# Graph layers on one core: rows through an HBM scratch in place of TensorE transposes

**Profile.** The page is one execution under the profiler, slowest core; times in us unless marked ns, Lnnn a source line. Parts: engine busy times, 40 slices in busy tenths (PEclk is TensorE's granted clock), DMA queues, the critical chain, the costliest instruction groups (busy, mean ns, idle before and its releaser), DMA issues. The chain is left out here.

```text
span 620.9 us, 12973 instructions
## 1 busy us (share of the span) xinstructions
PE 588.0 (95%) x4200; PEld 556.1 (90%) x4200; DVE 510.7 (82%) x1907; ACT 430.0 (69%) x1253; POOL 332.3 (54%) x424
## 2 busy tenths in 40 slices
PE   5989999999999999999999999999999999999754
PEld 4979999999999999999999999999999999988643
DVE  3478988898898888988988989889888898898841
ACT  2467767777777777777777777777777777777442
POOL 2554655665556656655566566555565665343222
PEclk9999999999999999999999999999999999999976
DMA  7211112110121211101111111011221110011100
GB/s 229 86 44 43 44 43 61 60 51 30 42 61 61 61 61 60 51 29 44 60 61 61 61 60 50 28 45 60 61 61 61 59 35 25 20 35 44 34 18 34
DMA packets 24767, 33.10 MB, mean 53 GB/s; under 512 B 2806, under 2 KB 15484, under 8 KB 24700
## 3 DMA queue, kind: packets, MB, share of 16 engines
q1 hardware_dynamic: 24700, 32.27, 16.7%
HBM read 23.87 MB, written 8.39 MB: 52 GB/s over the span
## 5 line engine op out<-in xcount | busy, mean ns | idle before, releaser
L73 PE MATMUL psum<-w_hi,h_hi 128*128 128x258 f32 (+2 forms) x512 | 165.6, 339 | 4.6 <-DVE w_lo L1012 2.5
L73 PE MATMUL psum<-w_lo,h_hi 128*128 128x258 f32 (+2 forms) x512 | 158.8, 328 | 0.0
L73 PE MATMUL psum<-w_hi,h_lo 128*128 128x258 f32 (+2 forms) x512 | 107.9, 335 | 0.0
L73 PEld LDWEIGHTS psum<-w_hi,h_hi 128*128 128x128 f32 x512 | 97.9, 191 | 11.1 <-DVE w_lo L1012 2.7
L73 PEld LDWEIGHTS psum<-w_lo,h_hi 128*128 128x128 f32 x512 | 98.2, 192 | 5.5
L424 POOL TENSOR_TENSOR rstd<-vareps,minus_half 128x2 f32<-128x2 f32 x32 | 22.1, 692 | 104.5 <-DVE vareps L1117 99.5
L73 PEld LDWEIGHTS psum<-w_hi,h_lo 128*128 128x128 f32 x512 | 75.7, 191 | 1.3
L479 POOL TENSOR_TENSOR y<-scaled,x 128x512 f32<-128x512 f32 x32 | 40.9, 1279 | 60.7 <-ACT scaled L658 60.7
L465 POOL TENSOR_TENSOR xb<-x,value_bias 128x512 f32<-128x512 f32 x32 | 41.0, 1281 | 46.8 <-DVE x L1185 41.8
L1258 DVE CUSTOM_DVE_ANT_0 alpha<-exp,adj 128x128 f32<-128x128 f32 x64 | 39.3, 648 | 22.6 <-ACT exp L664 22.6
L554 ACT ACTIVATE hop_upper<-psum 128x512 fp32r<-128x512 f32 x32 | 19.2, 599 | 43.3 <-PE psum L732 43.3
(11 more groups left out here) (158 smaller groups left out, 1899.9 us busy)
## 6 DMA issues: line engine op xcount, KB each, us to landing
x<-x_in SPq DMA_DIRECT2D x32, 256.0 KB, 3.5
adjT<-adjT_in SPq DMA_DIRECT2D x64, 128.0 KB, 2.2
y_out<-y SPq DMA_DIRECT2D x32, 256.0 KB, 2.4
adj<-adj_in SPq DMA_DIRECT2D x32, 128.0 KB, 2.1
w_all<-weights_in SPq DMA_DIRECT2D x1, 770.0 KB, 7.6
w_all<-weights_in SPq DMA_DIRECT2D x1, 640.0 KB, 7.2
w_setup<-setup_in SPq DMA_DIRECT2D x1, 517.0 KB, 5.6
w_setup<-setup_in SPq DMA_DIRECT2D x1, 514.0 KB, 4.5
```

The source lines that it names most:

```text
L73: last = pe.matmul(out, a, b, start=(start and n == 0), stop=(stop and n == len(steps) - 1))
```

**Timings so far.**

| | before |
|---|---|
| median of three runs | 622.38 us |
| the profiled execution: its own time, and span in the trace | 622.63 us, 620.9 us |
| TensorE matmul busy | 588.0 us, 95% |
| VectorE busy | 510.7 us, 82% |
| ScalarE busy | 430.0 us, 69% |
| GpSimd busy | 332.3 us, 54% |
| matmuls | 4200 |
| transfers from issue to landing | 2.1 to 3.5 us for adj, adjT, y and x |

**Task.**

```python
h = relu(layernorm(x)); x = x + L0(h, adj)   # adj * exp(q k^T), normalised, times value
h = relu(layernorm(x)); x = x + L1(h, adj)
    sj = Xw @ aw[:d, 0];  si = Xw @ aw[d:, 0]
    e = leaky_relu(sj[:, None, :] + si[:, :, None] + ab)
    alpha = A * exp(e);  transition = alpha / (sum(alpha, -1) + 1e-12)
    # H = X Wk0 + T X Wk1 + T T X Wk2 + biases, relu
h = relu(layernorm(x)); x = x + L2(h, adj)
    e = leaky_relu(Wh1 + Wh2^T);  attention = softmax(where(adj > 0.5, e, -9e15), axis=1)
    # elu(attention @ Wh)
h = relu(layernorm(x)); x = x + L3(h, adj)
    w = sum((q k^T) / 8 * adj, -1);  w = softmax(w, axis=nodes)
    # w * v
```

**Change tried.** Layer 1's sj, layer 2's Wh1 and layer 3's w of the first 30 pairs go from SBUF to a scratch in HBM (a put of 128 partitions with two numbers each) and come back to all 128 partitions (a get of 1 KB for each partition); both are issued by SyncE, six transfers more per pair. The last two pairs still use TensorE. Layer 3's softmax runs on all partitions at once, with the column's own exponential beside it, so its transpose back is gone for all pairs. Alpha and its sum are made by scalar_tensor_tensor (STT) in place of tensor_tensor_reduce, and epsilon is added in an operation of its own. The output is scaled straight into y. The PSUM banks are dealt out anew, each engine's order within a step is another one, and the first 11 and the last steps have orders of their own, written out. The first lines that follow are new functions, wh1 and w3 have puts and gets like those of sj; removed lines stand where they answer to new ones.

```diff
-STAGES = 9
+STEADY_FROM, STEADY_TO = 11, 28
+ROWS_BY_PE = 30
...
+        sj_scratch = nc.dram_tensor("sj_scratch", (2, N * G), F32, kind="Internal").ap()
+        wh1_scratch = nc.dram_tensor("wh1_scratch", (2, N * G), F32, kind="Internal").ap()
+        w3_scratch = nc.dram_tensor("w3_scratch", (2, N * G), F32, kind="Internal").ap()
+        sj_rows, wh1_rows, w3_rows = (sb(n, 2, N * G) for n in ("sj_rows", "wh1_rows", "w3_rows"))
...
+        def row_by_graph(turned, fetched, p, s):
+
+            if ROWS_BY_PE <= p:
+                return turned.rearrange("p (j n) -> p j n", j=G)
+            return fetched[:, s].rearrange("p (n j) -> p j n", j=G)
...
+            def do_sj_put(p):
+                s = p % 2
+                sync.wait_ge(s_hop2_cols, p + 1)
+                last = sync.dma_start(sj_scratch[s].rearrange("(n j) -> n j", j=G), hop2_cols[:, s, 1])
+                last.then_inc(s_sj_put[s], 16)
+
+            def do_sj_get(p):
+                s = p % 2
+                sync.wait_ge(s_sj_put[s], landed(p))
+                last = sync.dma_start(sj_rows[:, s], sj_scratch[s].partition_broadcast(P))
+                last.then_inc(s_sj_get[s], 16)
...
+            for k in range(STEADY_FROM, STEADY_TO):
+                do_load_x(k)
+                do_w3_put(k - 8)
+                do_load_adj1(k - 4)
+                do_wh1_put(k - 6)
+                do_load_adjT2(k - 6)
+                do_store(k - 9)
+                do_w3_get(k - 8)
+                do_load_adjT0(k - 3)
+                do_wh1_get(k - 6)
+                do_sj_put(k - 4)
+                do_sj_get(k - 4)
...
+            def do_out(p):
+                s = p % 2
+                pool.wait_ge(s_scaled3, p + 1)
+                last = pool.tensor_tensor(y[:, s], y[:, s], x3[:, s], ALU.add)
+                last.then_inc(s_out, 1)
...
+            def do_leaky1(p, free=None, count=0):
+                s = p % 2
+                if p < 30:
+                    act.wait_ge(s_sj_get[s], landed(p))
+                if p >= 30:
+                    act.wait_ge(s_sjrow, p - 29)
+                if free is not None:
+                    act.wait_ge(free, count)
+                row = row_by_graph(sjrow, sj_rows, p, s)
+                for j in range(G):
+                    last = act.activation(leaky1[:, s, j], row[:, j], ACT.Prelu, bias=hop2_cols[:, s, 0, j:j + 1], alpha=SLOPE)
+                last.then_inc(s_leaky1, 1)
...
+            def do_exp3(p):
+                s = p % 2
+                act.wait_ge(s_max3, p + 1)
+                row = row_by_graph(w3row, w3_rows, p, s)
+                for j in range(G):
+                    last = act.activation(exp3[:, s, j], row[:, j], ACT.Exp, bias=negmax3[:, s, j:j + 1], accum_out=sum3[:, s, j:j + 1])
+                last.then_inc(s_exp3, 1)
+
+            def do_expcol3(p):
+                s = p % 2
+                for j in range(G):
+                    last = act.activation(expcol3[:, s, j:j + 1], w3[:, s, j:j + 1], ACT.Exp, bias=negmax3[:, s, j:j + 1])
+                last.then_inc(s_expcol3, 1)
+
+            def do_scaled3(p):
+                s = p % 2
+                if p >= 2:
+                    act.wait_ge(s_store[s], landed(p - 2))
+                act.wait_ge(s_soft3, p + 1)
+                for j in range(G):
+                    last = act.activation(y[:, s, j], vqk_sb[:, s, j, 0:D], ACT.Identity, scale=w3col_sb[:, s, j:j + 1])
+                last.then_inc(s_scaled3, 1)
...
+            def do_sjrow(p, free=None, count=0):
+                s = p % 2
+                if free is not None:
+                    pe.wait_ge(free, count)
+                for j in range(G):
+                    last = pe.transpose(sjrow[:, N * j:N * (j + 1)], hop2_cols[:, s, 1, j:j + 1].broadcast_to([N, P]), ident[:, :])
+                last.then_inc(s_sjrow, 1)
...
+            def do_w3row(p):
+                s = p % 2
+                pe.wait_ge(s_w3, p + 1)
+                for j in range(G):
+                    last = pe.transpose(w3row[:, N * j:N * (j + 1)], w3[:, s, j:j + 1].broadcast_to([N, P]), ident[:, :])
+                last.then_inc(s_w3row, 1)
...
+            for k in range(STEADY_FROM, STEADY_TO):
+                do_score0(k - 3, s_x1, k - 3)
+                do_v2_hi(k - 7)
+                do_v2_lo(k - 7)
+                do_val0_lo(k - 2)
+                do_hop10_hi(k - 5)
+                do_turn0_0(k - 1)
+                do_turn0_1(k - 1)
+                do_turn1_0(k - 4)
+                do_turn1_1(k - 4)
+                do_transT(k - 5)
+                do_hop10_lo(k - 5)
+                do_hop1_t(k - 5)
+                do_hop2_hi(k - 4)
+                do_hop2_lo(k - 4)
+                do_turn3_0(k - 7)
+                do_turn3_1(k - 7)
+                do_hop0_t(k - 5)
+                do_mix0(k - 3)
+                do_vqk_hi(k - 7, s_hop2_rest, k - 3)
+                do_vqk_lo(k - 7)
+                do_keyq_hi(k - 2)
+                do_keyq_lo(k - 2)
+                do_mixh(k - 6)
+                do_adjk(k - 7)
+                do_val0_hi(k - 1)
...
-                    pe.wait_ge(s_w3, p + 1)
-                    pe.wait_ge(s_val0_out, upto(p + 7))
-                    last = pe.transpose(w3row, w3[:, s], ident[:, :])
-                    last.then_inc(s_w3row, 1)
...
-                    pe.wait_ge(s_soft3, before)
-                    last = pe.transpose(w3col, soft3[:, s], ident[0:G, 0:G])
-                    last.then_inc(s_w3col, 1)
...
-                    for j in range(G):
-                        last = vec.tensor_tensor_reduce(alpha[:, s, j], exp1[:, s, j], adj1[:, s, j], 1.0, ROWSUM_EPS, ALU.mult, ALU.add,
-                                                        accum_out=rowsum1[:, s, j:j + 1])
-                    last.then_inc(s_alpha, 1)
...
+            def do_alpha(p):
+                s = p % 2
+                vec.wait_ge(s_load_adj1[s], landed(p))
+                vec.wait_ge(s_exp1, p + 1)
+                for j in range(G):
+                    last = vec.scalar_tensor_tensor(alpha[:, s, j], exp1[:, s, j], 1.0, adj1[:, s, j], ALU.mult, ALU.mult,
+                                                    accum_out=rowsum1[:, s, j:j + 1])
+                last.then_inc(s_alpha, 1)
+
+            def do_rowsum1e(p):
+                s = p % 2
+                vec.wait_ge(s_alpha, p + 1)
+                last = vec.tensor_scalar(rowsum1e[:, s], rowsum1[:, s], ROWSUM_EPS, None, ALU.add)
+                last.then_inc(s_rowsum1e, 1)
+
+            def do_rowinv1(p):
+                s = p % 2
+                vec.wait_ge(s_rowsum1e, p + 1)
+                last = vec.reciprocal(rowinv1[:, s], rowsum1e[:, s])
+                last.then_inc(s_rowinv1, 1)
...
+            def do_z2(p):
+                s = p % 2
+                if p < 30:
+                    vec.wait_ge(s_wh1_get[s], landed(p))
+                vec.wait_ge(s_penalty, p + 1)
+                if p >= 30:
+                    vec.wait_ge(s_wh1row, p - 29)
+                row = row_by_graph(wh1row, wh1_rows, p, s)
+                for j in range(G):
+                    last = vec.scalar_tensor_tensor(z2[:, s, j], row[:, j], cols2[:, s, 1, j:j + 1], penalty[:, s, j], ALU.add, ALU.add)
+                last.then_inc(s_z2, 1)
...
+            def do_max3(p, free=None, count=0):
+                s = p % 2
+                if p < 30:
+                    vec.wait_ge(s_w3_get[s], landed(p))
+                if p >= 30:
+                    vec.wait_ge(s_w3row, p - 29)
+                if free is not None:
+                    vec.wait_ge(free, count)
+                last = vec.tensor_reduce(negmax3[:, s], row_by_graph(w3row, w3_rows, p, s), AX.X, ALU.max, negate=True)
+                last.then_inc(s_max3, 1)
+
+            def do_soft3(p):
+                s = p % 2
+                vec.wait_ge(s_suminv3, p + 1)
+                vec.wait_ge(s_expcol3, p + 1)
+                last = vec.tensor_tensor(w3col_sb[:, s], expcol3[:, s], suminv3[:, s], ALU.mult)
+                last.then_inc(s_soft3, 1)
```

More of the change, by code:

```diff
@@ L28, with landed @@
 S_COLS = 1031
[L31 to L62, removed]
+def landed(p):
+    return 16 * (p // 2) + 16
 def accumulate(pe, out, terms, start=False, stop=False):
@@ L262, in graph_layers_kernel @@
         s_dots2 = sem("dots2")
+        s_wh1_put = [sem(f"wh1_put_{i}") for i in range(2)]
+        s_wh1_get = [sem(f"wh1_get_{i}") for i in range(2)]
         s_wh1row = sem("wh1row")
@@ L290, in graph_layers_kernel @@
         s_w3 = sem("w3")
+        s_w3_put = [sem(f"w3_put_{i}") for i in range(2)]
+        s_w3_get = [sem(f"w3_get_{i}") for i in range(2)]
         s_w3row = sem("w3row")
@@ L334, in load_weights2 @@
                 load_w(WH, W_COLS, s_load_w2)
[L336 to L374, removed]
@@ new lines, in do_h0, with do_keyq_out @@
+            def do_h0(p):
+                s = p % 2
+                act.wait_ge(s_lo0, p + 1)
```

(246 more changed lines are left out.)

2911 lines of the change are left out of this document (2215 added, 696 removed).

**Effect.** Run time went up by 22.6%.

The kernel takes 765.19 us (757.85 to 769.86, four runs) against 621.75 us before on the same chip: the ratio is 1.2265, 95% interval 1.2167 to 1.2362. The slowest of the four, 769.86 us, counts as a slow execution and is left out of the ratio. The profiled execution's span is 765.4 us. TensorE has 180 matmuls fewer and yet is busy longer (626.9 us in place of 588.0), and it idles for 138 us.

The account below looks back on a forecast made before the run. The prediction took TensorE as the bound in the middle of the kernel. From 622.4 us it took 37.5 for transposes, added 4 for new waits and took 6 at the ends: about 583 us, range 569 to 600 us.

Parts of the forecast that it names:

- The trip takes about 5 us and should hide: Scratch put and get in sequence, about 5 us, hidden in the steady part behind at least half a pair of TensorE's work.
- late puts that hold back loads: Strongest way to no gain: on SyncE's one queue, each pair waits over 1.2 us for rows; then about 626 us.
- TensorE loses 37.5 us: Transposes taken off TensorE's list: 40.1 us together, less some 2.6 us kept for the last two pairs.
- the 40 us of the sum: Four kinds of transposes on TensorE: attention rows 12.2 us twice, layer 3's weights 8.7 and 7.0 us, together 40.1 us.
- The ends give 6 us: Ends of the kernel, ordered apart: TensorE busy only 6.28 of the last 16 us, so 6 us less.
- Alpha was priced right: VectorE: alpha at 648 ns becomes an STT of 335 ns; 64 save about 20 us, epsilon gives back perhaps 5.

**Why the prediction was wrong.**

**The main cause.** The change costs 143 us, 138 of them because of the trip through HBM: with all puts and gets left out, and the rest of the change kept, the kernel took 626.7 us in place of 765.2. The trip closes rings through lists that run in order. One turn in the trace: layer 3's w is put and lands 4.1 us later; the get waits for that, and the load of adjT that stands behind the get in SyncE's list lands 4.9 us after its own issue; GpSimd, in its order, does that adjT's product before layer 3's normalisation, on which TensorE's next products and the next w depend. That turn takes 21.5 us, and a step of the pipeline 21.4 us, where TensorE's own work fills 17.3. What holds the load back in the list is more than that one landing: SyncE spends most of the 4.1 us on other transfers, one of which waits for its own data, and stands only 0.55 us for the put.

**What the loss is made of.** In a row, each with less taken out and the first four from a single run each: no trip 626.7 us; the same transfers with nobody waiting for them 658.3; rows waited for by the layers, but gets not waiting for puts and adjT loaded ahead in the steady steps 682.1; adjT back behind the gets 721.7; gets waiting for their puts 765.2 (the median of four runs, which lie within 12 us). So traffic alone is 32 us, being waited for 24 (a little more, as adjT was moved ahead in the same run), the place of one load in SyncE's list 40, and the landing of the puts 43. The pieces depend on each other: moving the load ahead by itself, with all waits kept, won only 17 us (747.9), as another ring, of layer 2's rows with 8.6 us of put and get in it, holds at about 20 us.

They also lie in different places. The spans of the profiled executions differ by 140.5 us; 61 of these fall in fifteen steady steps, from the load of x of pair 12 to that of pair 27, 28 ahead of them and 52 behind. The first and the last steps have orders of their own. In the steady steps the load's place in the list costs 29 us, the traffic 23, the landing of the puts 7 and being waited for 2. Ahead of them and behind, the landing of the puts costs 39 us, being waited for 22, the load's place 10 and the traffic 9. There, in the kernel after from 512 us on, 25% of the chain of waits is the put and the get of layer 2's rows.

In TensorE's terms, with 4020 matmuls in both, the kernel after is 46 us longer busy than the one without a trip (626.9 and 580.8) and 94 us longer idle (138.5 and 44.1): with gaps in its work its granted clock was 0.91 between 300 and 400 us, and 1.00 in the kernel without a trip. Puts and gets issued from another engine's list than SyncE's were not tried.

**"The trip takes about 5 us and should hide": this step failed.** It was priced from transfers that land after 2.1 to 3.5 us in a quiet queue, and only against the work of the stage that waits for the row. Measured, put, issue and get take 7.5 to 8.9 us. And the row's consumer was not the only one to wait. An in-order engine that waits for a put to land, or for the data to be put, passes the wait on to the load behind it, and that load's consumer to all that stands behind on its own engine. The prediction named late puts that hold back loads as the way to no gain, with 626 us: the mechanism was right, its size was not. It charged some 1.2 us of waiting a pair, where a step with the trip is 4.1 us longer than without (21.4 and 17.3): a whole ring has to fit in a step, not one late row.

The Trainium skill, "DMA: Bandwidth & Descriptors", section "Two DMAs through the same engine are not ordered", says that a transfer that reads what an earlier one wrote has to wait for the earlier one's semaphore before it is issued, on one queue as well. The kernel does this, and this trace has the price: 175.5 us of SyncE's time.

**"TensorE loses 37.5 us": over-sized.** The transposes were priced at the busy time of their rows, 40.1 us for 192 of them, 0.21 us each. But matmuls overlap across rows, too: the busy times of all TensorE's rows before add up to 998 us, and their durations to 1,284 us, while TensorE was busy for 588. With the transposes put back into the steady steps, two took 0.22 us in the chain of waits, 0.11 us each, where one lasts 273 ns from its start to its end: at that price the six of a pair are 0.66 us and not 1.25, and the 40 us of the sum some 21. Of that the kernel without a trip kept 0.41 us a step, 13 us if all 32 pairs had it, with TensorE at 99.5% where it was at 100%. TensorE's busy time over the whole kernel fell by 7 us, from 588.0 to 580.8, for 180 matmuls fewer.

The Trainium skill, "TensorE: Matmul & The Clock Gate", section "Step-by-step: what each phase is for", says that one matmul's drain overlaps the next one's fill, so that in a stream they stand closer than one's latency; the two numbers, 273 ns and 0.11 us, agree with it.

**"The ends give 6 us": wrong in sign.** With the trip left out the kernel still ends 4.0 us later in the trace than before (624.9 and 620.9 us). It issues the load of x of pair 12 at 163.37 us in place of 154.22, 9.2 us late; it wins 6.2 us in the next fifteen steps; and behind them it loses 1.0 us more. So the ends cost some 10 us, nearly all at the start. There TensorE was busy 16.8 of the first 30 us against 22.3, since x of the second pair now loads behind layer 1's adj and the weights, and its statistics stand on VectorE ahead of the split of the weights; TensorE's first product with the split weights began at 18.99 us in place of 13.97. What the other 4 us at the start are was not looked into.

**Alpha was priced right; what it gave was not tried apart.** STT took 353 ns in place of 648, some 19 us less on VectorE, and the epsilon gave back 6. In the steady steps TensorE was 100% busy before and 99.5% without the trip, so that a lighter VectorE had little to give there.

**The new order within a step** is not what failed: without the trip it ran at 17.3 us with TensorE 99.5% busy.

**What to carry to other kernels.**

Before a step on the fullest engine is sent through memory, follow the wait round: which in-order list issues the transfers, what stands behind them there, and what stands behind that on the next engine, until the ring closes; its whole length, with two landings in it, has to be shorter than one step of the pipeline. Put loads that depend on nothing ahead of any transfer that waits, for another transfer or for its data: moving one such load was worth 17 us here with the gets waiting for their puts, and 40 us without. And price what is taken off a pipelined engine by the distance between starts, or by the engine's busy time over its instructions, and not by the duration of one; where the durations add up to more than the busy time, they overlap.

**What the runs showed of the hardware.**

Transfers that nobody waits for are not free: six more small ones a pair, with twice the packets in all (50,688 against 24,766 without a trip), took the DMA share between 300 and 400 us only from 0.18 to 0.37, and yet the median landing of adjT went from 2.8 to 5.1 us and the kernel from 626.7 to 658.3 us. In that run the load of adjT stood behind the idle transfers in SyncE's list. A put of 1 KB (128 partitions with 8 bytes each) took nearly as long to land as the loads of 128 KB beside it: medians of 3.1 to 4.1 us against 4.6 to 5.3. And issuing a transfer, 0.3 to 0.4 us as a rule, now and then took SyncE 1 to over 3 us; the kernel without a trip has such issues too, up to 2.2 us in its steady steps, so the added traffic alone does not explain them, and the cause stays open.
